# Two-layer transformer on 8 cores: attention of layer 1 begins two tiles into the values of group 6, the first output products stand between the last projections, accumulator banks and their releases change

## The diff under test

- Layer 0: scores of tiles with up to eight blocks of columns begin in turn at bank 0 and bank 2 of `ps` (`score_at`), and wait for the exponential of the tile but one before; `g` from chunk 24 on and `kh` take `p_n` and `p_t` in turn (`g_bank`). The norms of later tiles (`prep`) are put at other tiles, and `o_stat` of tiles 0 to 7 is put with the values' bias.
- `middle` stops before the values of group 6. `beside` puts these with attention: none during tile 24, then 1.3 steps after each chunk. After the second query pair of group 7 the 65th step has been dealt and the rate is 1.0; the gelu of group 0 and its four `w_post` stand between the projections that are left.
- The values of tiles 24 to 27 are released by halves; attention's loads for pair blocks 1 and 2 are put behind tile 24 and within the values; four more `t2` buffers (over `cz`).
- `last` has no stretches of attention alone in its first group, deals more of attention beside `down` and `w_post` of later groups (`18 * LIGHT` is `26 * LIGHT`), puts the last `w_post` of group 7 amid `down`, the loads of the down weights at every fourth chunk, and `fin` (the division that frees attention's accumulators) ahead of norm steps put within the last 1.5 us of the plan.

No matmul is added or taken away.

```diff
+def score_at(T):
+    i = T % NT
+    return (i % 2) * 1024 if i < 8 else 0
+def g_bank(n):
+    return n % 3 if n < 24 else (0 if n % 2 else 3)
...
-        if T >= 1:
-            self.until("e", T - 1)
+        if T >= 2:
+            self.until("e", max(T - 2, 0) if 1 <= T % NT < 8 else T - 1)
         self.put("s", T)
...
             if G == 6:
                 self.until("mix", "r", 7, 7)
                 self.put("prefetch")
-                for J in range(NK):
-                    self.put("kvq", J)
+                self.put("kvq", 0)
+                break
...
-        self.credit += 4 / 3
+        self.credit += self.rate
...
     def beside(self):
         self.until("qk_n", 5, False, 3)
-        self.until("flip", "c", 27)
         self.pair_left = list(self.pair_had)
         self.ab_had = [("pair", self.pair_had[2])] * 2
         self.att = self.attention()
+        self.rate = 0.0
+        for T in range(24, 28):
+            self.n_v_tile(T)
+            if T == 24:
+                self.rate = 1.3
+                self.put("kvq", 1)
+            elif T == 26:
+                self.put("kvq", 2)
+        self.rate = 1.3
...
-        for is_q in (True, False):
-            for p in range(4):
-                self.n_qk(7, is_q, p)
-                if is_q and p == 1:
-                    ...
+        self.n_qk(7, True, 0)
+        self.n_qk(7, True, 1)
+        self.go(max(0, 65 - self.n_att))
+        self.rate = 1.0
+        for n in range(NW):
+            self.put("w_in", n)
+        self.n_qk(7, True, 2)
+        self.until("gelu", 0)
+        for T in range(4):
+            for _ in self.w_post(T):
+                self.deal(0.0)
+            if T == 1:
+                self.n_qk(7, True, 3)
+            elif T == 2:
+                self.n_qk(7, False, 0)
+        for p in range(1, 4):
+            self.n_qk(7, False, p)
         self.deal()
         self.bound(1)
...
     def finish(self, J):
-        self.put("fin", J)
+        n = len(self.steps)
+        while n and self.put_at[n - 1] > self.now - 1.5 and self.steps[n - 1][0] in (
+                "x3", "x3_stat", "p_stat", "d_stat", "d_norm", "z"):
+            n -= 1
+        self.at.add(("fin", J))
+        self.steps.insert(n, ("fin", J))
...
-            if G == 1:
-                yield 6.0
             yield from self.w_post(4 * (G - 1))
-        if G == 1:
-            for T in range(1, 4):
-                yield from self.w_post(T)
-            yield 14.0
...
-            cf = (18 * LIGHT if G >= 2 else 20.0) + (8 * LIGHT + 48 * 8 * U if G <= 8 else 0.0)
+            cf = (26 * LIGHT if G >= 2 else 0.0) + (48 * 8 * U if G <= 8 else 0.0)
...
         elif step == "kh":
-            pe.wait_ge(S_.relu, oc)
+            if oc >= 2:
+                pe.wait_ge(S_.relu, oc - 1)
...
-            chunk(M.p_n[:], M.w["fk"], oc, M.xk, TG).then_inc(S_.fk, 1)
+            chunk(M.gb[0 if oc % 2 else 3], M.w["fk"], oc, M.xk, TG).then_inc(S_.fk, 1)
```

More of the change, by code:

```diff
@@ L69, in __init__ @@
         self.x1_out, self.x2_out = some("x1_out", 4), some("x2_out", 4)
-        self.t2_out, self.v_out = some("t2_out", 5), some("v_out", 3)
+        self.t2_out, self.v_out = some("t2_out", 9), some("v_out", 3)
         self.cast = one("cast")
@@ L239, in __init__ @@
         self.wu = [sb(f"c_wu{i}", D, BF16) for i in range(NW)]
+        z_at = self.off
         self.cz = [sb(f"c_z{i}", D, F32) for i in range(2)]
+        assert self.off <= e1
+        self.off = z_at
+        self.t2 += [sb(f"b_t{5 + i}", D, BF16) for i in range(4)]
         assert self.off <= e1
@@ L259, in psum @@
         self.acc = [p_t[:].bitcast(F32), p_n[:]]
-        self.gb = [p_n[:], ps[:, 2048:2560], ps[:, 2560:3072]]
+        self.gb = [p_n[:], ps[:, 2048:2560], ps[:, 2560:3072], p_t[:].bitcast(F32)]
 def place(t, k):
@@ L304, in n_half, with n_v @@
     return T + 1 if T < 28 else 28 + 2 * (T - 28) + h + 1
+def n_v(T, h=1):
+    return T + 1 if T < 24 else 24 + 2 * (T - 24) + h + 1
 def n_keys(G, p):
@@ L385, in ab_free @@
     elif who[0] == "nv":
-        w.wait_ge(sems.v1_ev, n_half(*who[1:]))
+        w.wait_ge(sems.v1_ev, n_v(*who[1:]))
     elif who[0] == "nqk":
@@ L442, in __init__ @@
     def __init__(self):
-        self.steps, self.at = [], set()
+        self.steps, self.at, self.put_at = [], set(), []
         self.now, self.due, self.n, self.inside = 0.0, [], 0, False
@@ L448, in put @@
         self.steps.append(step)
+        self.put_at.append(self.now)
     def after(self, us, go):
@@ L478, in __init__ @@
         self.turn_n, self.turn_at, self.d_turn, self.d_turns = {}, [], {}, [0, 0]
-        self.t2, self.t2_had, self.n_t2 = {}, [None] * 5, 0
-        self.out_n, self.outs = {}, [0] * 5
+        self.t2, self.t2_had, self.n_t2 = {}, [None] * 9, 0
+        self.out_n, self.outs = {}, [0] * 9
         self.pair, self.pair_had, self.n_pair = {}, [None] * 3, 0
@@ L513, in take_t2 @@
         self.n_t2 += 1
-        k = n % 4 if n < 8 else (n - 8) % 5
+        k = n % 4 if n < 8 else ((n - 8) % 5 if n < 148 else 5 + n % 4)
         self.t2[who] = k, self.t2_had[k]
@@ L598, in first_v @@
         self.put("v0", T)
-        self.after(3.6, lambda: self.put("v0_bias", T))
+        self.after(3.6, lambda: (self.put("v0_bias", T), self.put("o_stat", T)))
         self.tick(16 * U)
@@ L623, in layer0 @@
             self.first_v(T)
-        self.until("v0_bias", 7)
+        self.until("o_stat", 7)
         for T in range(2):
@@ L644, in tile @@
         ncols = (T % NT + 1) * 128
-        if T + 12 < 32:
+        if T < 8:
+            if T % 2 == 0:
+                self.prep(12 + T // 2)
+        elif T < 12:
+            self.prep(2 * T)
+            self.after(5.0, lambda: self.prep(2 * T + 1))
+        elif T < 20:
             self.prep(T + 12)
@@ L673, in tile @@
             self.tick(16 * U)
-        self.put("o_stat", T)
+            self.put("o_stat", T)
         def root():
@@ L686, in tile @@
         if G < 7:
-            self.g_chunk(G + 1, 2 * ti + 1)
             if ti == 3:
                 self.w_col(G + 1)
+            self.g_chunk(G + 1, 2 * ti + 1)
         else:
@@ L802, in middle @@
                 self.put("prefetch")
-                for J in range(NK):
-                    self.put("kvq", J)
+                self.put("kvq", 0)
+                break
             for ti in range(4):
                 self.v_tile(4 * G + ti)
[L807 to L810, removed]
+                self.after(1.0, lambda G=G, ti=ti: self.prep1(G + 2, ti))
             for p in range(4):
@@ L820, in middle, with deal @@
         self.beside()
-    def deal(self):
-        self.tick(8 * U)
+    def deal(self, us=8 * U):
+        self.tick(us)
         if self.sum_due is not None:
@@ L885, in beside @@
         self.put("wp_load")
-        for is_q in (True, False):
-            for p in range(4):
-                self.n_qk(7, is_q, p)
-                if is_q and p == 1:
[L890 to L895, removed]
+        self.until("x2_out", 31)
+        self.put("last")
+        for T in range(3):
+            self.load_x2(T)
+        self.n_qk(7, True, 0)
[15 more added lines that the diff above has]
+            self.n_qk(7, False, p)
         self.deal()
@@ L906, in finish @@
     def finish(self, J):
-        self.put("fin", J)
+        n = len(self.steps)
[4 more added lines that the diff above has]
+        self.steps.insert(n, ("fin", J))
+        self.put_at.insert(n, self.now)
         if J + NK < 64:
@@ L975, in gate_up @@
                 self.put("w_in", n + NW)
-            if G == 0 and hc % 3 == 1 and hc < 18:
-                self.put("wd_load", hc // 3)
+            if G == 0 and hc % 4 == 1:
+                self.put("wd_load", hc // 4)
             self.tick(8 * U)
@@ L1009, in ffn @@
                 yield 0.0
-        if G <= 8:
+        if 2 <= G <= 8:
             self.until("gelu", G - 1)
-            if G == 1:
-                yield 6.0
             yield from self.w_post(4 * (G - 1))
-        if G == 1:
-            for T in range(1, 4):
-                yield from self.w_post(T)
-            yield 14.0
-        else:
+        if G >= 2:
             for k, w in enumerate(self.down(4 * (G - 2) + 1)):
@@ L1025, in ffn @@
                 yield from self.w_post(4 * (G - 1) + 2)
-            yield from self.down(4 * (G - 2) + 2)
-            if G <= 8:
+            for k, w in enumerate(self.down(4 * (G - 2) + 2)):
+                yield w
+                if k == 2 and G == 8:
+                    yield from self.w_post(4 * (G - 1) + 3)
+            if G < 8:
                 yield from self.w_post(4 * (G - 1) + 3)
@@ L1033, in last @@
     def last(self):
+        self.n_ab += self.n_ab % 2
         for G in range(1, 10):
@@ L1140, in pe_program @@
             n = 8 * G + oc
-            b = n % 3 if n < 24 else 0
+            b = g_bank(n)
             pe.wait_ge(S_.uw, 1)
@@ L1146, in pe_program @@
             pe.wait_ge(S_.m_dve, 8)
```

(58 more changed lines are left out.)

## The program it belongs to

```python
# layer 0
S_ = tril(Q @ K.T) / 32          # Q = X@Wq + bq, K = X@Wk + bk, width 1024; the rest are zeros, not -inf
A = softmax(S_, axis=2)
out = einsum('bqk,bql->bql', A, V)   # the row sum of A (which is 1) times V = X@Wv + bv
# layer 0, feed-forward: xr, xk mix each token with the one before it
r = sigmoid(xr @ W_r.T); k = square(relu(xk @ W_k.T)); out = r * (k @ W_v.T)
# layer 1, attention, 16 heads of 64, not causal
attn = softmax(Q @ K.T / 8); P = gelu(attn @ V) @ Wpost; out = X + P
# layer 1, feed-forward, hidden 3072, int weights / 127
out = (silu(x @ wg.T) * (x @ wu.T)) @ wd.T
```

## Baseline

| what | value |
|---|---|
| time, median of 3 runs | 3002.08 us (2991.68 to 3100.26) |
| profiled execution: time, span of its slowest core | 2996.45 us, 2995.3 us |
| PE busy in the span | 2806.9 us (94%) |
| ACT, DVE busy in the span | 1589.5 us (53%), 1423.0 us (48%) |
| exponentials of attention | x1024, mean 1112 ns, from 1086.0 to 2790.3 us |
| 130 to 510 us (layer 0 after its first products): PE busy | 63.01 + 76.86 + 63.84 + 48.44 + 45.09 + 52.63 = 349.87 of 380 us |
| 510 to 570 us (end of layer 0, begin of `middle`): PE busy, clock | 38.81 of 60 us, 0.83 |
| 1240 to 1290 us: PE busy, clock | 41.52 of 50 us, 0.93 |
| 1440 to 2790 us: PE's waits with a named releaser | 14.8 + 5.7 + 1.1 = 21.6 us |
| 2790 to 2995 us (after the last exponential): the same | 5.0 + 2.3 + 1.0 + 0.8 + 0.6 = 9.7 us |

### Profiler output for the unedited kernel

How to read it: one execution, slowest core, us unless ns; L and a number is a source line. 1 busy time by engine, 2 the same in 40 slices (tenths; PEclk the granted TensorE clock), 3 DMA queues, 4 the chain that set the end, 5 groups by cost and what they waited for, 6 DMA issues and landing times.

```text
span 2995.3 us, 58518 instructions; the slowest of 8 cores (2971.7 to 2995.3 us)
## 1 busy us (share of the span) xinstructions
PE 2806.9 (94%) x20806; PEld 1284.8 (43%) x20806; DVE 1423.0 (48%) x2432; ACT 1589.5 (53%) x1692; POOL 453.5 (15%) x1164
## 2 busy tenths in 40 slices
PE   6899898799999989887999999999999999999998
PEld 3444443344444434433444444444444444444433
DVE  2666677366676643243253263352352442442543
ACT  3333222233323348775757858758758768668210
POOL 2232325022222110010020020020010110100200
PEclk9999999899999999998999999999999999999999
DMA  8666858788766462637654454554454454553442
GB/s 162 174 186 154 187 133 183 139 178 174 144 143 160 119 177 83 172 104 185 191 164 148 158 154 163 149 168 142 157 158 154 151 167 142 151 166 126 131 133 89
DMA packets 357804, 458.40 MB, mean 153 GB/s; under 512 B 210832, under 2 KB 241552, under 8 KB 356368
## 3 DMA queue, kind: packets, MB, share of 16 engines
q1 hardware_dynamic: 340656, 414.81, 48.5%
q0 software_dynamic: 16864, 39.85, 9.0%
HBM read 361.25 MB, written 105.91 MB: 156 GB/s over the span
## 4 chain that ended last, share of the span: by engine, by line
PE 78%; DMA 6%; DVE 6%; issue 4%; ACT 2%; SPq 2%; POOL 2%; DVEq 0%; POOLq 0%; ACTq 0%
PE ps L1351 11%; PE ps L1065 11%; PE ps L1358 11%; PE ps L1369 10%; PE ps L1058 9%; PE ps L1315 8%; PE p_t L1331 5%; PE p_n L1331 4%; PE ps L1178 3%; PE ps L1103 2%; DMA s_x<-r_xt 2%; PE p_n L1058 2%; ACT c_pt L1503 1%; DMA a_wkT<-l_wkT 1%; DMA r_xa<-s_x 1%
## 5 line engine op out<-in xcount | busy, mean ns | idle before, releaser
L1503 ACT ACTIVATE c_pt<-ps,negm 128x1024 bf16<-128x1024 f32 x1024 | 1081.3, 1112 | 327.8 <-PE ps L1317 327.6
L1351 PE MATMUL ps<-c_h,c_wg 128*128 128x512 bf16 x1536 | 366.2, 381 | 27.4 <-DMA c_h<-c_h 20.6
L1850 DVE SCALAR_TENSOR_TENSOR c_th<-c_th,ps 128x512 f32<-128x512 f32 x192 | 132.1, 688 | 507.0 <-ACT c_th L1516 507.0
L1358 PE MATMUL ps<-c_h,c_wu 128*128 128x512 bf16 x1536 | 364.0, 380 | 0.8 <-DVE c_hh L1863 0.8
L1315 PE MATMUL ps<-c_q,c_k 64*128 64x512 bf16 x1024 | 315.6, 383 | 42.2 <-ACT c_pt L1503 34.3
L1369 PE MATMUL ps<-c_wd,c_hh 128*128 128x512 bf16 x1536 | 348.4, 380 | 4.4 <-DVE c_o L1807 2.3
L1317 PE MATMUL ps<-c_q,c_k 64*128 64x512 bf16 x1024 | 316.6, 384 | 0.0
L1331 PE MATMUL p_t<-c_v,c_pt 128*128 128x65 bf16 x4096 | 277.9, 195 | 14.8 <-DVE c_ar L1789 14.8
L1331 PEld LDWEIGHTS p_t<-c_v,c_pt 128*128 128x128 bf16 x4096 | 186.6, 98 | 210.4 <-issue 210.1
L1331 PE MATMUL p_n<-c_v,c_pt 128*128 128x65 bf16 x4096 | 271.9, 194 | 0.0
L1516 ACT ACTIVATE c_th<-ps 128x512 f32<-128x512 f32 x192 | 114.7, 597 | 240.3 <-PE ps L1351 239.7
(11 more groups left out here) (204 smaller groups left out, 3504.6 us busy)
## 6 DMA issues: line engine op xcount, KB each, us to landing
c_wg<-s_wg SPq DMA_DIRECT2D x192, 256.0 KB, 3.2
c_wu<-s_wu SPq DMA_DIRECT2D x192, 256.0 KB, 3.9
c_v<-s_v SPq DMA_DIRECT2D x64, 576.0 KB, 5.1
s_x<-r_xt SPq DMA_DIRECT2D x64, 512.0 KB, 5.5
c_k<-s_k SPq DMA_DIRECT2D x64, 512.0 KB, 4.0
r_xa<-x SPq DMA_DIRECT2D x32, 512.0 KB, 5.3
r_xt<-x SPq DMA_DIRECT2D x32, 512.0 KB, 4.3
r_xa<-s_x SPq DMA_DIRECT2D x32, 512.0 KB, 5.1
```

The lines of the kernel that those rows point to most:

```text
L1351: ins = mm(M.ab[0], M.wg[n % NW][:, dc * 128:(dc + 1) * 128], M.h3[:, dc * TG:(dc + 1) * TG], start=(dc == 0), stop=(dc == DC - 1))
L1358: ins = mm(M.ab[1], M.wu[n % NW][:, dc * 128:(dc + 1) * 128], M.h3[:, dc * TG:(dc + 1) * TG], start=(dc == 0), stop=(dc == DC - 1))
L1503: do(M.pt[n % 4][:], M.pair[n % 2], AF.Exp, bias=M.negm[:, at:at + 1]).then_inc(S_.exp, 1)
L1850: e.scalar_tensor_tensor(M.cth[n % 2][:], M.cth[n % 2][:], 1.0, M.ab[0], op0=ALU.add, op1=ALU.mult).then_inc(S_.gate_ev, 1)
```

## Expected

TensorE was taken to bound the kernel, busy for 94% of the span, so only idle time and clock could be won: 28 + 14 + 7 + 4 = 53 us, 47 kept, giving 2955 us, range 2920 to 2985 us.

## Measured

The edit saved 1.6% of the run time.

The changed kernel takes 2950.4 us (median of 4 runs, 2946.89 to 3046.85), the kernel before 2998.16 us (4 runs). The ratio is 0.9843, with a 95% interval of 0.982 to 0.9866: 1.6% faster, about 47 us. A few runs of each kernel were disturbed on the chip and are some per cent longer; the ratios here leave them out.

The account below looks back on a forecast made before the run.

Parts of the forecast that it names:

- the first: From 1240 to 1290 us, where attention begins and neighbouring stretches: less idle time plus a few microseconds of clock, 28 us.
- the last: Last stage: the moved last output product saves about 4 us of the second, 5 us wait for turned rows.
- the second: Layer 0: second score place takes most of 10.6 us, second bank of g most of 6.6, kh some more: 14 us.
- the third: Last stage: earlier releases of the accumulators save about 7 of 14.8 us.
- the 7.7 us wait where attention begins: Where attention begins, PE stands 7.7 us behind a value eviction; claimed to fall to about 3 us.
- the waits of scores behind exponentials: Largest wait, 34.3 us: stays mostly, as a rate of 1.3 is near 4/3 and PE was busy 132.4 of 150 us.
- The 6.6 us that `w` waited for the last eviction of `g`: Layer 0: the second bank of g was to take up most of this 6.6 us.
- The discount: The sum of 53 us was cut to 47, since chunks that arrive early will meet some transfers.
- The border between layer 0 and the feed-forward: Loads there start when layer 0 ends, so the border should move with it.

## Review

### Why the prediction came out right in its sum, and where its steps missed

The forecast was 47 us less; the measured ratio of 0.9843 is 47 us less. Of the four terms behind it (28, 14, 7 and 4 us) the first and the last held, the second had the right size for a wrong reason, and the third was nothing; that the sum met is in part luck. Near half of the gain comes from the first output products between the last projections, over a quarter from norms of layer 0 that now stand at other tiles.

**The main cause.** The largest part is the stage from the last values of group 6 to the first gate product, 306.8 us before and 281.8 after. It comes from the four output products of group 0, which now stand between the last projections. With them put back behind the projections, together with the stretches of attention alone around them, and all else kept, the stage took 303.6 us and the kernel 0.9918 of the time before (0.9891 to 0.9945) instead of 0.9843. The chain runs from an output product over the addition, the norm and the turned rows to the first gate product; from the last output product to that gate product 29.9 us passed before the change and 22.1 us after it (core 7). Before, PE had only attention beside it and stood 15.6 us at its end; now projections stand there, and the gate product waits 0.3 us at most on any core. The forecast of 28 us for this stage held (25), by this mechanism. What the release of values by halves, the loads put elsewhere and the four more buffers are worth was not tried.

**Inside that stage, two terms were off.** The forecast took the 7.7 us wait where attention begins down to 3. It took another name: 6.9 us (core 5) for attention's first loads. With attention begun only behind the values the kernel took 0.9845 (0.9792 to 0.9899), so the early start, the first thing that the change names, brought nothing to the whole that could be measured; the stage itself took 277.8 us without it against 281.8 with it, less on every core, so there it cost about 4 us. And the waits of scores behind exponentials, forecast to stay mostly at 34.3 us, fell to 22.7. With the output products and their stretches of attention alone put back they were 28.2, so these account for near half of the fall; the rest was not traced.

**Layer 0: the right size, the wrong reason.** The forecast gave 14 us to the second score place, the second bank of `g` and `kh`; layer 0 became 13.3 us shorter. That the two sizes met is luck. For with one score place again it took 3 us more, with one bank for `g` and `kh` 1 us more. With the norms of later tiles at every tile again it took 14.7 us more, all of the gain and a little over. The forecast did not look at this part at all. In one tile of that kernel the trace shows how. DVE does the statistics of those norms ahead of the row maximum in its order; so the exponential comes late (ACT waited 9.0 us for it from 108 to 170 us, against 2.6 us in the changed kernel), the norm and the evictions behind the exponential on ACT come late too, and PE waits: in all of layer 0, 13.7 us for evictions of `g` and 9.0 us for exponentials, against 6.7 and 3.9 us. Whether the statistics on DVE or the norms on ACT cost more was not tried apart. By the Trainium skill, "DVE: scalar operands, raw-bit mode, write accounting and state across instructions", section "Flops that outlive an instruction", the queue of DVE is one in-order queue; the trace agrees, with the 0.69 + 0.68 us of statistics standing ahead of a row maximum whose scores were there. That the other changes of layer 0, the banks with them, bring nothing without the moved norms is shown (layer 0 then took 459.1 us, against 457.7 before); that the moved norms alone would give 13 us was not tried. The 6.6 us that `w` waited for the last eviction of `g` were forecast to go mostly; they became 6.7 us of scores waiting for the same eviction, since both need it.

**Earlier release of the accumulators: nothing, where 7 us was forecast.** PE waited 14.8 us, 6 times, for the division behind the first gate product, before and after (core 7). The code says why: `finish` moves `fin` ahead of norm steps only while the last step in the list is one of those, but it is called right behind a `weigh`, so the loop ends at once and the order stays as it was. PE's waits from 1310 to 2740 us in the kernel after (core 7; before, L1331 with the same numbers):

```profile
PE p_t L1386 <- DVE c_ar L1847: 14.8, 6, 2.8
```

The forecast took the change by its name and did not follow the list. The same holds for a line of the section on the change above: `26 * LIGHT` is the old `18 * LIGHT` with the `8 * LIGHT` of the output products drawn in, so for groups 2 to 8 nothing is dealt otherwise.

**The end.** The 4 us from the last output product of group 7, now amid a down product, were 5.4 us. The gate product that waited 4.96 us for its turned rows now waits 0.94 us for `c_o`, which DVE writes, and the granted clock, 0.66 in the 10 us from 2852 us before, is 1.00 there (core 7). This was read from the two traces, not tried by itself.

**The discount.** 6 us were kept back for chunks that arrive early and meet transfers. One such meeting is there, the 3.9 to 6.9 us for attention's first loads; but that the 6 us made up for the 7 us that the accumulators did not give is luck. The border between layer 0 and the feed-forward did move with layer 0, as forecast: the stage behind it, `middle`, grew by 1.3 us only.

### What to carry to other kernels

When PE stands still behind a chain over several engines (product, norm, turned rows, next product), start that chain as early as its inputs allow and keep independent products back to stand beside it; here that was near half of the gain. An earlier start of the next stage is worth nothing while its first loads are not there: here it cost about 4 us in its stage. When a tile's wait names ACT, follow it one engine further: the norms of later tiles, with their statistics ahead of a row maximum on DVE, cost more (14.7 us) than the missing score place and bank (3 and 1 us). And before a reordering is priced, follow the list that it acts on: one such step here never moved anything.

### What the runs showed of the hardware

The clock falls with the waits and adds to their price. In the kernel with the norms put back (core 7), PE stood from 129 to 135 us; the 5 us after that ran at 0.50 of the clock, the lower of its two levels of 1.2 and 2.4 GHz, then it rose again. The columns are the stretch, its length, the busy time of PE, PEld, DVE, ACT and POOL with their instructions, the granted clock (the mean of the stretch), the share of DMA and GB/s:

```profile
129.00:135.00 6.00, 0.01 (x1) 0.00 (x0) 2.85 (x8) 2.67 (x5) 2.72 (x10) 0.93 0.91 206
135.00:140.00 5.00, 4.94 (x18) 2.36 (x19) 3.62 (x9) 0.00 (x0) 1.85 (x7) 0.50 0.61 185
140.00:150.00 10.00, 10.00 (x49) 4.81 (x48) 5.64 (x11) 5.18 (x9) 4.75 (x13) 0.95 0.84 224
```

The 16 score matmuls behind that wait took 4.43 us; the same group in the changed kernel, behind a wait of 0.93 us, took 2.33 us. So a wait of 6.05 us cost 2.1 us more in slow matmuls of that group alone. By the Trainium skill, "TensorE: Matmul & The Clock Gate", section "What's actually happening", a gate lets a part of the clock's pulses through by how busy PE has been; the trace agrees, with the 0.50 that follows the idle stretch. A shorter wait did it too: in the kernel before (core 7), a score group of 8 matmuls behind a wait of 2.26 us, with one of 0.80 us 7 us ahead of it, took 2.96 us where 1.89 is usual, at a granted clock of 0.62 on the average (124.5 to 127.3 us):

```profile
117.34 1.46 PE L1178 MATMUL ps<-a_h0a,a_g 128*128 128x384 bf16 x8 [0.80 <-ACT a_e L1430]
...
124.52 2.96 PE L1178 MATMUL ps<-a_h0a,a_g 128*128 128x512 bf16 x8 [2.26 <-ACT a_e L1430]
```

Of layer 0's 13.3 us, 5.9 us are PE's busy time (407.2 to 401.3 us) for the same products, with the granted clock of the stage up from 0.978 to 0.990 (medians of the cores): that is clock that came back as the waits went.
